# Reordering the first node stage of a two-layer graph network: root, row addition and skip product

**Trace summary.** How to read it: one execution, slowest core, us unless ns; L and a number is a source line. 1 busy time by engine, 2 the same in 40 slices (tenths; PEclk the granted TensorE clock), 3 DMA queues, 4 the chain that set the end, 5 groups by cost and what they waited for, 6 DMA issues and landing times. The chain is left out here.

```text
span 3754.9 us, 61960 instructions
## 1 busy us (share of the span) xinstructions
PE 2771.1 (74%) x11423; PEld 1961.8 (52%) x11423; DVE 2613.0 (70%) x11340; ACT 2075.1 (55%) x6533; POOL 2693.8 (72%) x2654
## 2 busy tenths in 40 slices
PE   5888888988858888888888767666666675455454
PEld 4667777776735555555555455555555554122121
DVE  5777777777767777777777455556565665688787
ACT  1232323332248888888888644444444444478777
POOL 5777777777747777777777477777777775777774
PEclk9999999999979999999999755555555555677776
DMA  3444444444435555555555433333333332566665
GB/s 91 138 135 135 136 134 143 134 135 134 132 113 176 172 171 170 175 177 174 171 173 173 138 100 106 103 100 102 102 102 100 103 106 90 154 189 200 194 198 166
DMA packets 265286, 529.89 MB, mean 141 GB/s; under 512 B 58189, under 2 KB 60945, under 8 KB 264993
## 3 DMA queue, kind: packets, MB, share of 16 engines
q1 hardware_dynamic: 189585, 371.09, 28.8%
q0 software_dynamic: 75408, 156.24, 16.2%
HBM read 293.21 MB, written 233.89 MB: 140 GB/s over the span
## 5 line engine op out<-in xcount | busy, mean ns | idle before, releaser
L629 POOL DMA_INDIRECT arena<-xl_d,srcs x392 | 410.5, 1047 | 135.7 <-issue 118.9
L658 POOL DMA_INDIRECT arena<-gat_d,a_lasti x392 | 396.0, 1010 | 136.6 <-issue 131.4
L565 POOL DMA_INDIRECT arena<-in_x,srcs x392 | 375.7, 958 | 144.2 <-issue 144.2
L570 POOL DMA_INDIRECT arena<-in_x,dsts x392 | 386.0, 985 | 119.5 <-issue 100.3
L684 ACT ACTIVATE arena<-arena,b_nbias,b_rstd 128x128 f32<-128x128 f32 x1176 | 463.2, 492 | 5.1 <-DVE b_nbias L967 5.1
L1533 PE MATMUL bank<-att,arena 128*128 128x4 f32 x784 | 224.4, 357 | 321.4 <-ACT arena L1316 321.4
L629 POOL DMA_INDIRECT arena<-xr_d,dsts x392 | 373.6, 953 | 119.5 <-issue 81.1
L1533 PEld LDWEIGHTS bank<-att,arena 128*128 128x128 f32 x784 | 209.6, 327 | 475.8 <-ACT arena L1316 475.8
L598 POOL DMA_INDIRECT arena<-agg_d,a_lasti x392 | 374.0, 954 | 110.4 <-issue 69.1
L1408 PE MATMUL bank<-ident,arena 128*128 128x128 f32 x1568 | 249.6, 294 | 249.7 <-DMA arena<-in_x,srcs 143.2
L1408 PEld LDWEIGHTS bank<-ident,arena 128*128 128x128 f32 x1568 | 174.5, 145 | 389.8 <-ACT arena L684 183.6
(11 more groups left out here) (237 smaller groups left out, 7431.2 us busy)
## 6 DMA issues: line engine op xcount, KB each, us to landing
state_d<-arena SPq DMA_DIRECT2D x98, 520.0 KB
gat_d<-arena SPq DMA_DIRECT2D x98, 272.0 KB, 2.3
agg_d<-arena SPq DMA_DIRECT2D x98, 256.0 KB
arena<-in_xT SPq DMA_DIRECT2D x98, 256.0 KB, 4.1
arena<-in_x SPq DMA_DIRECT2D x98, 256.0 KB
x_d<-arena SPq DMA_DIRECT2D x98, 256.0 KB, 2.6
xl_d<-arena SPq DMA_DIRECT2D x98, 256.0 KB
xr_d<-arena SPq DMA_DIRECT2D x98, 256.0 KB
```

The source lines that it names most:

```text
L565: eng.indirect_dma_start(a.xs[ring(s, GATHERED)][:, j * P:(j + 1) * P], None, t["x"][:, :], bass.IndirectOffsetOnAxis(ap=srcs[:, at_col + ...
L570: eng.indirect_dma_start(a.xd[ring(s, GATHERED)][:, j * QCOL:j * QCOL + P], None, t["x"][:, :], bass.IndirectOffsetOnAxis(ap=dsts[:, at_co ...
L629: eng.indirect_dma_start(buf[ring(s, GATHERED)][:, j * P:(j + 1) * P], None, tab[:, :], bass.IndirectOffsetOnAxis(ap=col[:, at_col + j:at_ ...
L658: eng.indirect_dma_start(d.g[s % 4][:, j * GROW:(j + 1) * GROW], None, gat_d[:, :], bass.IndirectOffsetOnAxis(ap=a.lasti[:, n:n + 1].bitca ...
```

**Old kernel.**

- time, median of 3: 3747.36 us (3746.25 to 3755.84)
- profiled execution, its own time: 3756.8 us
- its span: 3754.9 us
- busy in the stretch 1500 to 2000 us: PE, DVE, ACT, POOL: 423.50, 362.61, 420.56, 359.90 us
- granted TensorE clock in that stretch: 1.00
- ACT L1266, h1T from PSUM, mean: 776 ns
- ACT L1272 and L1282, the two wide evacuations, mean: 687 ns each
- ACT L1276, the root, mean: 207 ns
- DVE L965, the product of means and scales, mean: 1166 ns
- POOL L606, L611, L613, mean: 1281, 1266, 1273 ns

**Task.**

```
# layer 0, out = mean over heads of the attention's sums
h  = layernorm(x + out + x @ Wskip.T + bskip, ln1_g, ln1_b)
f  = leaky_relu(h @ W1.T + b1, 0.01) @ W2.T + b2
x1 = layernorm(x + layernorm(h + f, ln2_g, ln2_b))
# layer 1 begins
h1 = relu(layernorm(x1) * gamma + beta)
xl, xr = h1 @ W_l + b_l, h1 @ W_r + b_r
# ... edge attention with xl[src], xr[dst], bias, norm
return layernorm(x1 + gat_out)
```

**Modification.** Four pieces of program order move. On ScalarE the root of all four variances comes before the first wide evacuation instead of between the two. On GpSimd the addition of a row to xb is made for block s-3 at the end of step s, instead of for block s-4 between the gathers and the product. So that xb is there, SyncE issues its load for block s-2 in step s instead of s-3; the load still waits until y3 of two blocks earlier has been made, since that frees its buffer. On TensorE the skip product of block s comes ahead of the transposes of z4.

```diff
@@ SyncE, b_step
-                g = back(s, 3)
+                g = back(s, 2)
                 if active(g):
                     k = parity(g)
                     if since(g, 2):
                         eng.wait_ge(b.y3_ready, total(back(g, 2), 3))
                     eng.dma_start(b.xb[k], t["x"][bass.ds(at(g, W), W), :].rearrange("(p j) f -> p (j f)", p=P)).then_inc(b.xb_in[k], 16)
@@ GpSimd, b_step
                 g = back(s, 4)
                 if active(g):
                     k = parity(g)
-                    eng.wait_ge(b.xb_in[k], slot(g, 16))
-                    eng.tensor_tensor(lanes(b.xb[k]), lanes(b.xb[k]), rows[:, 2:3, :].to_broadcast([P, LANES, P]), ALU.add).then_inc(b.y3_ready, 1)
                     eng.wait_ge(b.ln[1].applied, total(g, LANES))
...
                     eng.tensor_tensor(b.y3[k], b.y3[k], b.xb[k], ALU.add).then_inc(b.y3_ready, 1)
+                g = back(s, 3)
+                if active(g):
+                    k = parity(g)
+                    eng.wait_ge(b.xb_in[k], slot(g, 16))
+                    eng.tensor_tensor(lanes(b.xb[k]), lanes(b.xb[k]), rows[:, 2:3, :].to_broadcast([P, LANES, P]), ALU.add).then_inc(b.y3_ready, 1)
@@ ScalarE, b_step
+                eng.wait_ge(b.widened, total(s, 2))
+                if since(s, 1):
+                    eng.wait_ge(b.ready, total(back(s, 1), 3))
+                eng.activation(b.sd[:, :, :], b.wide[:, :, :], ACT.Sqrt).then_inc(b.root, 1)
                 g = back(s, 3)
                 if active(g):
                     eng.wait_ge(b.up, part(g, 2, 1))
                     if since(g, 1):
                         eng.wait_ge(b.down, total(back(g, 1), 1))
                     eng.activation(b.f[0], bank[3][:, :], ACT.Relu, bias=cols[:, 0:1]).then_inc(b.act_up, 1)
-                eng.wait_ge(b.widened, total(s, 2))
-                if since(s, 1):
-                    eng.wait_ge(b.ready, total(back(s, 1), 3))
-                eng.activation(b.sd[:, :, :], b.wide[:, :, :], ACT.Sqrt).then_inc(b.root, 1)
@@ TensorE, b_step
-                g = back(s, NORM_LAG[3])
-                if active(g):
-                    eng.wait_ge(b.ln[3].applied, total(g, LANES))
-                    if since(g, 1):
-                        eng.wait_ge(b.lr_ready, total(back(g, 1), 2))
-                    turn(bank[6], b.z4, b.turned4)
                 if active(s):
...
                     mm.then_inc(b.skipped, 1)
+                g = back(s, NORM_LAG[3])
+                if active(g):
+                    eng.wait_ge(b.ln[3].applied, total(g, LANES))
+                    if since(g, 1):
+                        eng.wait_ge(b.lr_ready, total(back(g, 1), 2))
+                    turn(bank[6], b.z4, b.turned4)
```

**Effect.** Slower: a run takes 5.4% more time than it did.

The changed kernel takes 3954.6 us (median of 4, 3946.01 to 3959.15) against 3748.27 us of the kernel before in the same runs: a ratio of 1.0544, 95% interval 1.052 to 1.0568, so 206 us more. The forecast was 3935 us in 3855 to 3995.

What follows compares the result with a forecast made beforehand. The prediction took a ring through SyncE's in-order queue to bound the node stage: its terms were added to 12.5 us a step, 2.0 more, about 190 us over some 96 steps, giving 3935 us, range 3855 to 3995.

Steps and rivals of the forecast that it cites:

- ring: Node stage: held x load, stores behind it, h1T landing and ScalarE's next normalisations wait in a circle, 12.5 us a step.
- The sum: Predicted length of one node-stage step, added term by term from the old profile: 12.5 us, 2.0 more than before.
- From the start of the normalisations to the load's issue: ScalarE's normalisation start to end of GpSimd's L613, 4.2 us, then 0.2 to SyncE's x load.
- Four more issues in the queue: SyncE, behind the held x load: four issues at about 0.54 us each, 2.2 us.
- Landing of the h1T store until ScalarE starts: The h1T store issued by SyncE takes 3.6 us to land before ScalarE can write its buffer.
- handovers: Passing from one link of the chain to the next, 0.1 us a step in all.
- Evacuation, root and two wide evacuations: ScalarE before its next normalisations: L1266 0.78 us, root 0.21, two wide evacuations 1.38.
- the two middle terms: SyncE's four issues behind the x load, 2.2 us, and the landing of h1T, 3.6 us.
- 9.5 us a step: Possible node-stage step with the root moved and GpSimd's addition clear of VectorE's bias product, against about 10.5 us.
- next to nothing from the skip product: TensorE: the skip product moves within its slack and is worth nearly nothing.
- the closed hole: ScalarE's wait for the biases before the normalisations, about 1.0 us a step, closes when the root moves ahead.
- The way it could have ended otherwise: h1T store lands before ScalarE returns to its buffer, closed wait gives about 3650 us; chance of faster 0.07.

**Why the prediction was right.**

The prediction said slower, 3935 us in 3855 to 3995, and 3954.6 us was measured, 1.0544 times the kernel before (1.052 to 1.0568).

**Main cause.** SyncE's queue is in order. The change asks for the x rows of block s-2 in place of s-3, and the load waits for the y3 that frees its buffer; with the smaller lag that is the y3 of the same step's normalisations, not of the step before. The stores of x1, xl, xr and h1T stand behind this wait, and ScalarE's h1T evacuation of the next step needs the buffer of that h1T store. That is a ring of 12.80 us a step against 10.53 before, and ScalarE waited 150.6 us in 500 us for the store, for which it had not waited before. With the lag of three put back in the changed kernel, one number, it took 3661.0 us; the lag of two alone in the kernel before took 3961.5 us. With the lag of two and the load still in front, but the h1T store issued two places sooner behind it, it took 3798.7 us. With the lag of two and the load behind the stores it took 3658.6 us, in nearly the queue order of the lag of three. The load itself is not earlier: in both kernels it is issued 0.19 us after the sum that frees its buffer. So it is neither an earlier load nor the moved work, but the stores that stand behind the wait.

**The sum.** It was made before the result, term by term from the old rows, and each term can be set beside one turn of the ring in the changed kernel's trace. From the start of the normalisations to the load's issue: 4.4 us predicted, 1704.92 - 1700.53 = 4.39 measured. Four more issues in the queue: 2.2 against 2.33. Landing of the h1T store until ScalarE starts: 3.7, handovers of 0.1 among them, against 4.16 (median landing 3.8). Evacuation, root and two wide evacuations: 2.37, the sum of their durations, against 1.92, since in the profile each of the four spans runs about 0.1 us into the next one.

The prediction added these terms up to 12.5 us; they make 12.67. By its own terms, then, the step is 2.14 us longer than 10.53, which over its 96 steps is 205 us and a time of about 3953 us; the slip is most of why 3935 lies 20 us under the measured 3954.6. The mechanism and every link were right. That the sum came so near, 12.67 against 12.80, is luck in part: the landing was put 0.46 us too short and ScalarE's part 0.45 us too long, and the two cancel.

Moving the h1T store two places ahead shortened the two middle terms to 1.07 and 3.45 us and left the others at 4.38 and 1.92: the place in the queue sets the price.

That a wait of the issuing queue holds its transfers, and not a wait in the DMA engines, is also how the Trainium skill has it (DMA: Bandwidth & Descriptors, section "Anatomy of one DMA — SWDGE (gpsimd) path", on transfers that GpSimd issues): DMA engines don't wait on semaphores, the issuing sequencer does. The trace agrees for SyncE: 365.0 us of waiting in 500 us stand at its load, and the stores behind it are issued within 2.33 us after it.

**What the rest of the change is worth.** The prediction said that 9.5 us a step would be possible with the root moved and GpSimd's addition out of the way, and next to nothing from the skip product. With the lag of three back the step takes 500 / 52 = 9.6 us. The root alone in the kernel before gave 3702.4 us, about half of the gain; the row addition on top of it the other half. With the lag of three, the skip product put back changed nothing that can be measured (3669.9 against 3661.0 us in another group of runs, ratios to the kernel before 0.9792 and 0.9781). So the closed hole would have been an improvement of 2.2%, paid for more than three times over by one lag.

**The way it could have ended otherwise** was that the store lands before ScalarE comes back to its buffer, at about 3650 us. The prediction put the landing at 3.6 us, and at 1.6 for no loss at all. In the measured turn it is 4.16 us from the store's issue to ScalarE's start; by that turn no loss at all would have needed 1.9 us (4.16 less the 2.27 by which the ring exceeds 10.53), and a step of 9.6 us about 1.0 us.

**What to carry to other kernels.**

When a lag in one engine's queue is shortened, read what each wait in that queue now waits for and what stands behind it in order: an early load with a late wait belongs behind the stores that free other engines' buffers. Close the chain of waits into a ring and add it up from the old rows, with issue gaps and landing, and check the addition; if the ring is longer than the step that the busiest engine sets, the engine's holes don't matter. And measure a compound change piece by piece: here three parts together gained 2.2% and the fourth lost more.

**What was not expected of the hardware.**

VectorE's small product of means and scales, 128x12 with two inputs in SBUF, took 1312 ns (median) in the kernel before and 170 ns where GpSimd's row addition did not run beside it. Of the 105 such products in its node stage, the 79 that overlapped the row addition took 0.50 to 1.97 us and the 26 that did not 170 to 173 ns. Two rows of its timeline show the two starting together and ending together:

```profile
1706.41 1.32 DVE L965 SCALAR_TENSOR_TENSOR b_nbias<-b_mv,b_rstd 128x12 f32<-128x12 f32 x1
1706.42 1.27 POOL L606 TENSOR_TENSOR arena<-arena,rows 128x512 f32<-128x512 f32 x1
```

The clash was foreseen; what was not is that moving ScalarE's root alone would leave it in part of the steps: 641 ns on average, and in 19 of 49 steps ScalarE still waited about 1.0 us for the biases. When the row addition was moved directly behind GpSimd's sum, the product took 170 ns on average. The Trainium skill (GPSIMD Engine Reference, section "Specifications") says that GpSimd shares its SBUF interfaces with VectorE and contends with instructions in a 2-port perf mode or with two SBUF inputs. For two inputs these numbers agree with it. An operation with one input can be held too: in the kernel before with the load's lag of two and nothing else, L947 took 538 ns on average (191 ns in the changed kernel), and 1.25 us in this step, beside the row addition; no run shows in which mode it ran.

```profile
1712.58 1.28 POOL L606 TENSOR_TENSOR arena<-arena,rows 128x512 f32<-128x512 f32 x1
1712.65 1.25 DVE L947 TENSOR_SCALAR b_wide<-b_mv 128x12 f32<-128x12 f32 x1
```

TensorE's granted clock was 1.00 of 2.4 GHz in the stretch of the kernel before and 0.92 in that of the changed kernel, so part of the time it had the level of 1.2 GHz. In that stretch it stood waiting for the late h1T, ahead of the projections, for 88.0 us over 39 steps. No TensorE work stands in the turn of the ring, so by that turn the lower clock adds nothing to it. With the h1T store issued two places sooner behind the held load that wait was 46.0 us over 44 steps and the clock 0.99.
